# v spread into the state's buffer by way of DRAM, with the first pair of rows by TensorE

### What does this kernel compute?

```python
r, k, v = (xr @ Wr.T), (xk @ Wk.T), (xv @ Wv.T)     # each (b, l, 32 heads, 8)
def step(s, rkvw):                                  # s: (b, h, i, j), scanned over the tokens
    r_t, k_t, v_t, w_t = rkvw
    a = k_t[..., :, None] * v_t[..., None, :]
    out = jnp.einsum('bhi,bhij->bhj', r_t, u * a + s)
    s = a + w_t[..., :, None] * s
    return (s, out)
```

### What does the change do?

For groups 0 to 2, vT is stored once to a DRAM buffer, and after that store has landed six transfers read it from there, each row repeated eight times, into `wkv`, in whole rows of 2,048 bytes that begin on a multiple of 64 bytes (the buffer is shifted by 15 elements; the last element of a row falls on the next row's first, which `state_in` writes). The first pair of rows comes from TensorE by `spread`, as all rows of group 3 did and do. The order of the rows j is 0, 2, 4, 6, 1, 3, 5, 7. The lists of steps of TensorE, ScalarE, VectorE and GpSimd are new throughout, the PSUM banks too; TensorE's has `spread.0.0`, `spread.0.1` and `spread.0.2` in addition. Of the lists only these three new steps with their neighbours are shown.

```diff
 BY_DMA = GROUPS - 1
+SETS_PE = 1
+ROW = 16
+J_AT = [0, 2, 4, 6, 1, 3, 5, 7]
 ORDER, "pe":
+    kvr.0.0:1 decay_in.0.0:7 kvr.1.0:1 spread.0.0:73 decay_out.0.0:1 kvr.2.0:7
+    kvr.0.1:3 scores.1.2:1064 scores_rest.1.2 decay_in.0.1:3 spread.0.1:15 kvr.1.1:3
+    kvr.0.2:0 scores.1.3:6257 scores_rest.1.3 decay_in.0.2:4 kvr.1.2:6 spread.0.2:75
...
 def by_pe(n):
-    return max(n - BY_DMA, 0)
+    return SET * SETS_PE * min(n, BY_DMA) + S2 * max(n - BY_DMA, 0)
+def sent(j, n):
+    return n < BY_DMA and j >= SET * SETS_PE
...
-        wkv = sb("wkv", P, S2, HALF * GB, SEQ)
+        wkv_rows = sb("wkv", P, ROW + S2 * HALF * T)
+        wkv = wkv_rows[:, ROW - 1:ROW - 1 + S2 * HALF * T].rearrange("p (j c t) -> p j c t", j=S2, t=SEQ)
+        v_rows = nc.dram_tensor("v_rows", (BY_DMA, P, HALF * T), F32).ap()
...
             def spreads(n):
                 sp.wait_ge(s_kvr_ev, 3 * n + 1)
-                for j in range(S2):
+                sp.dma_start(v_rows[n], in_line(vT, n)).then_inc(s_v_stored, 16)
+                sp.wait_ge(s_v_stored, 16 * n + 16)
+                for q in range(SETS_PE, SETS):
                     if old(n):
-                        sp.wait_ge(s_wkv_mm, S2 * (old(n) - 1) + j + 1)
-                    row = 32 * (j % RJ) + j // RJ * HH
-                    rows_ = in_line(vT, n)[row:row + HH, 0:HALF * width(n) - 1].unsqueeze(1).broadcast_to([HH, S2, HALF * width(n) - 1])
-                    sp.dma_start(lines(wkv[:, j], n)[:, 1:], rows_).then_inc(s_spread[j // SET], 16)
+                        sp.wait_ge(s_wkv_mm, S2 * (old(n) - 1) + min(SET * (q + 1) + 1, S2))
+                    row = 32 * (J_AT[SET * q] % RJ) + J_AT[SET * q] // RJ * HH
+                    first = ROW + SET * q * HALF * T
+                    for k in range(SET):
+                        at = row + 2 * 32 * k
+                        rows_ = v_rows[n, at:at + HH, :].unsqueeze(1).broadcast_to([HH, S2, HALF * T])
+                        sp.dma_start(wkv_rows[:, first + k * HALF * T:first + (k + 1) * HALF * T], rows_).then_inc(s_spread[q], 16)
...
             def spread(q, n):   # (and wkv_sum alike: J_AT[j] for j)
-                    at = slice(32 * (j % RJ), 32 * (j % RJ) + 32)
-                    sel = C_SEL + j // RJ * P
+                    at = slice(32 * (J_AT[j] % RJ), 32 * (J_AT[j] % RJ) + 32)
+                    sel = C_SEL + J_AT[j] // RJ * P
...
             def kvr_out(i, n):
                 if old(n) and i == 0:
-                    for q in range(SETS):
-                        act.wait_ge(s_spread[q], 16 * SET * by_dma(old(n)))
-                    if by_pe(old(n)):
-                        act.wait_ge(s_vb_mm, S2 * by_pe(old(n)))
+                    act.wait_ge(s_v_stored, 16 * by_dma(old(n)))
+                    act.wait_ge(s_vb_mm, by_pe(old(n)))
...
             def state_in(q, n):
-                if n < BY_DMA:
+                if sent(SET * q, n):
                     act.wait_ge(s_spread[q], 16 * SET * (n + 1))
...
             def kv(j, n):
-                if n < BY_DMA:
+                if sent(j, n):
                     dve.wait_ge(s_spread[j // SET], 16 * SET * (n + 1))
                     v.tensor_tensor(line, line, k, ALU.mult).then_inc(s_kv, 1)
                 else:
-                    dve.wait_ge(s_vb_mm, S2 * by_pe(n) + j + 1)
+                    dve.wait_ge(s_vb_mm, by_pe(n) + j + 1)
```

More of the change, by code:

```diff
@@ L113 @@
-    spread.3.3:64 kvr.2.3:1 bonus.0.3:6 mix.4.3:4 wkv_sum.0.3:1 ffn_gate.0.2:2 wkv_sum.1.3 wkv_sum.2.3 wkv_sum.3.3
-    heads_turn.0.3:6 gate_in.0.3:4 y_turn.0.3:0 ffn_value.0.2:6 wkv_out.0.3:0 norm_turn.4.3:0 ffn_key_last.0.3:06
-    ffn_gate.0.3:0 ffn_value.0.3:6""",
+    warm.0.0:0 warm.1.0:1 warm.2.0:0 warm.3.0:1 norm_turn.0.0:0 warm.4.0:1 key.0.0:2 query.0.0:1 norm_turn.0.1:0
+    scores.0.0:2345 scores_rest.0.0 key.0.1:0 value.0.0:3 query.0.1:4 probs_turn.0.0:3 probs_turn.1.0:5 weigh.0.0:34
@@ new lines @@
+    weigh.1.0 probs_turn.2.0:5 probs_turn.3.0:0 weigh.2.0 weigh.3.0 scores.0.1:0521 scores_rest.0.1 attended_turn.0.0:4
+    key.1.0:3 attention_out.0.0:2 value.1.0:4 value.0.1:2 probs_turn.0.1:1 norm_turn.1.0:3 query.1.0:1 probs_turn.1.1:2
+    scores.1.0:3506 scores_rest.1.0 weigh.0.1:17 probs_turn.2.1:2 probs_turn.3.1:3 weigh.1.1 weigh.2.1 weigh.3.1 key.1.1:6
+    probs_turn.4.0:1 attended_turn.0.1:7 weigh.4.0:14 attention_out.0.1:3 probs_turn.5.0:7 probs_turn.6.0:0 probs_turn.7.0:2
+    weigh.5.0 weigh.6.0 weigh.7.0 attended_turn.1.0:1 norm_turn.1.1:4 attention_out.1.0:2 query.1.1:4 value.1.1:2
@@ new lines @@
+    scores.1.1:4610 norm_turn.2.0:7 scores_rest.1.1 mlp_up.0.0:3 mlp_up.1.0:6 mlp_up.2.0:4 mlp_up.3.0:6 mlp_down.0.0:0
+    mlp_down.1.0 mlp_down.2.0 mlp_down.3.0 probs_turn.4.1:6 probs_turn.5.1:4 probs_turn.6.1:2 probs_turn.7.1:0
+    norm_turn.0.2:6 weigh.4.1:43 weigh.5.1 weigh.6.1 norm_turn.3.0:0 query.0.2:6 weigh.7.1 lora_in.0.0:0 attended_turn.1.1:3
+    mix.0.0:4217 mix.4.0:3 attention_out.1.1:0 kvr.0.0:1 decay_in.0.0:7 kvr.1.0:1 spread.0.0:73 decay_out.0.0:1 kvr.2.0:7
+    norm_turn.2.1:1 key.0.2:3 value.0.2:6 mlp_up.0.1:7 mlp_up.1.1:1 mlp_up.2.1:3 mlp_down.0.1:7 mlp_up.3.1:1 scores.0.2:3602
@@ new lines @@
+    scores_rest.0.2 mlp_down.1.1 bonus.0.0:1 wkv_sum.0.0:4 wkv_sum.1.0 wkv_sum.2.0 wkv_sum.3.0 gate_in.0.0:3
+    heads_turn.0.0:0 key.1.2:4 mlp_down.2.1 value.1.2:2 mlp_down.3.1 probs_turn.0.2:4 y_turn.0.0:6 probs_turn.1.2:0
+    weigh.0.2:41 probs_turn.2.2:3 wkv_out.0.0:0 probs_turn.3.2:7 weigh.1.2 weigh.2.2 weigh.3.2 norm_turn.3.1:7
+    attended_turn.0.2:4 norm_turn.4.0:1 attention_out.0.2:7 lora_in.0.1:1 ffn_key.0.0:7 mix.0.1:1403 norm_turn.1.2:6
+    mix.4.1:5 query.1.2:1 kvr.0.1:3 scores.1.2:1064 scores_rest.1.2 decay_in.0.1:3 spread.0.1:15 kvr.1.1:3 ffn_value.0.0:4
@@ new lines @@
+    norm_turn.0.3:3 decay_out.0.1:1 probs_turn.4.2:2 kvr.2.1:7 probs_turn.5.2:3 ffn_gate.0.0:5 probs_turn.6.2:1
+    probs_turn.7.2:2 weigh.4.2:60 weigh.5.2 weigh.6.2 weigh.7.2 key.0.3:7 attended_turn.1.2:0 query.0.3:6
+    attention_out.1.2:5 bonus.0.1:7 scores.0.3:6021 scores_rest.0.3 value.0.3:5 gate_in.0.1:6 norm_turn.2.2:0 wkv_sum.0.1:3
+    wkv_sum.1.1 mlp_up.0.2:0 mlp_up.1.2:7 mlp_up.2.2:2 mlp_up.3.2:7 mlp_down.0.2:0 wkv_sum.2.1 wkv_sum.3.1 mlp_down.1.2
+    heads_turn.0.1:3 mlp_down.2.2 probs_turn.0.3:6 probs_turn.1.3:7 mlp_down.3.2 probs_turn.2.3:7 probs_turn.3.3:6
@@ new lines @@
+    weigh.0.3:52 weigh.1.3 weigh.2.3 weigh.3.3 y_turn.0.1:3 key.1.3:6 norm_turn.3.2:2 attended_turn.0.3:3 wkv_out.0.1:5
+    attention_out.0.3:3 lora_in.0.2:6 value.1.3:3 mix.0.2:6524 norm_turn.1.3:7 norm_turn.4.1:0 query.1.3:6 kvr.0.2:0
+    scores.1.3:6257 scores_rest.1.3 decay_in.0.2:4 kvr.1.2:6 spread.0.2:75 mix.4.2:6 decay_out.0.2:7 probs_turn.4.3:4
+    kvr.2.2:5 ffn_key.0.1:7 probs_turn.5.3:4 weigh.4.3:20 probs_turn.6.3:5 probs_turn.7.3:3 weigh.5.3 weigh.6.3 weigh.7.3
+    ffn_gate.0.1:6 attended_turn.1.3:0 bonus.0.2:2 attention_out.1.3:3 wkv_sum.0.2:6 ffn_value.0.1:7 gate_in.0.2:3
@@ new lines @@
+    norm_turn.2.3:0 wkv_sum.1.2 mlp_up.0.3:5 mlp_up.1.3:0 mlp_up.2.3:4 wkv_sum.2.2 wkv_sum.3.2 mlp_down.0.3:2
+    heads_turn.0.2:6 mlp_down.1.3 mlp_up.3.3:4 mlp_down.2.3 y_turn.0.2:6 mlp_down.3.3 wkv_out.0.2:6 norm_turn.3.3:6
+    norm_turn.4.2:6 lora_in.0.3:2 mix.0.3:6734 ffn_key.0.2:2 kvr.0.3:7 decay_in.0.3:4 spread.0.3:72 kvr.1.3:4
+    decay_out.0.3:3 spread.1.3:46 spread.2.3:70 kvr.2.3:2 spread.3.3:76 bonus.0.3:0 wkv_sum.0.3:6 wkv_sum.1.3 ffn_gate.0.2:7
+    wkv_sum.2.3 wkv_sum.3.3 mix.4.3:0 heads_turn.0.3:2 gate_in.0.3:0 ffn_value.0.2:6 y_turn.0.3:7 wkv_out.0.3:7
@@ L136 @@
[L136 to L139, removed]
+    query_out.0.1 probs_out.0.0 probs_out.1.0 probs_exp.2.0 probs_exp.3.0 probs_out.2.0 probs_out.3.0 attended.0.0
@@ new lines @@
+    key_out.1.0 probs_exp.0.1 norm.1.0 probs_out.0.1 normed.1.0 value_out.0.1 probs_exp.1.1 query_out.1.0 probs_exp.2.1
+    probs_exp.3.1 probs_out.1.1 probs_out.2.1 probs_out.3.1 value_out.1.0 probs_exp.4.0 probs_out.4.0 attended.0.1
+    probs_exp.5.0 probs_exp.6.0 probs_exp.7.0 probs_out.5.0 probs_out.6.0 probs_out.7.0 norm.1.1 attended.1.0 normed.1.1
+    key_out.1.1 query_out.1.1 norm.2.0 normed.2.0 gelu.0.0 gelu.1.0 value_out.1.1 gelu.2.0 probs_exp.4.1 gelu.3.0
+    probs_exp.5.1 norm.0.2 probs_exp.6.1 probs_exp.7.1 probs_out.4.1 probs_out.5.1 state_in.0.0 probs_out.6.1 probs_out.7.1
@@ new lines @@
+    normed.0.2 normed.3.0 lora_out.0.0 attended.1.1 kvr_out.0.0 decay_tanh.0.0 kvr_out.1.0 norm.2.1 decay_exp.0.0
+    query_out.0.2 state_in.1.0 state_in.2.0 kvr_out.2.0 normed.2.1 key_out.0.2 gelu.0.1 state_in.3.0 value_out.0.2 gelu.1.1
+    gelu.2.1 gelu.3.1 square.0.0 key_out.1.2 probs_exp.0.2 probs_exp.1.2 gate_tanh.0.0 probs_exp.2.2 probs_out.0.2 y_out.0.0
+    probs_out.1.2 probs_exp.3.2 probs_out.2.2 probs_out.3.2 normed.3.1 attended.0.2 normed.4.0 lora_out.0.1 norm.1.2
+    normed.1.2 norm.0.3 query_out.1.2 kvr_out.0.1 decay_tanh.0.1 state_in.0.1 ffn_square.0.0 kvr_out.1.1 value_out.1.2
@@ new lines @@
```

(80 more changed lines are left out.)

89 lines of the change are left out of this document (2 added, 87 removed).

### What does the profiler show before the change?

The page is one execution under the profiler, slowest core; times in us unless marked ns, Lnnn a source line. Parts: engine busy times, 40 slices in busy tenths (PEclk is TensorE's granted clock), DMA queues, the critical chain, the costliest instruction groups (busy, mean ns, idle before and its releaser), DMA issues. The chain is left out here.

```text
span 360.9 us, 6233 instructions
## 1 busy us (share of the span) xinstructions
PE 310.1 (86%) x2330; PEld 233.8 (65%) x2330; DVE 255.4 (71%) x527; ACT 170.3 (47%) x349; POOL 111.0 (31%) x117
## 2 busy tenths in 40 slices
PE   7888898999994998899799999869899859787645
PEld 3667786787683777767587787656677627343434
DVE  3277695465716999849689998886797863797641
ACT  2684876794434524944436775525444131402111
POOL 4055660462540043169211421670330005101000
PEclk9999999999998799999899999996999967959878
DMA  7786300100098000003840000097000000000000
GB/s 216 222 306 206 122 2 0 31 1 2 2 107 126 3 0 15 15 3 34 126 75 31 2 1 3 8 113 112 2 0 32 0 0 0 1 2 0 29 1 29
DMA packets 9677, 17.84 MB, mean 49 GB/s; under 512 B 2224, under 2 KB 8624, under 8 KB 9136
## 3 DMA queue, kind: packets, MB, share of 16 engines
q1 hardware_dynamic: 9648, 17.46, 22.4%
HBM read 10.13 MB, written 1.05 MB: 31 GB/s over the span
## 5 line engine op out<-in xcount | busy, mean ns | idle before, releaser
L621 PE MATMUL bank<-hT,W 128*128 128x256 f32 x224 | 55.4, 398 | 6.2 <-ACT k_bd L981 4.7
L621 PEld LDWEIGHTS bank<-hT,W 128*128 128x128 f32 x224 | 43.3, 198 | 16.5 <-ACT k_bd L981 5.1
L1508 POOL TENSOR_TENSOR probs<-probs,mask1b 128x512 f32<-128x512 f32 x16 | 21.6, 1369 | 61.9 <-DVE probs L1217 61.9
L1348 DVE TENSOR_TENSOR_SCAN wkv<-dec,wkv 128x512 f32<-128x512 f32 x32 | 38.4, 1223 | 2.2 <-ACT dec L1051 2.2
L621 PE MATMUL bank<-xm,W 128*128 128x256 f32 (+1 forms) x144 | 38.2, 415 | 0.9 <-POOL xm L1525 0.9
L1525 POOL TENSOR_TENSOR xm<-xm,xe 128x512 f32<-128x512 f32 x20 | 24.7, 1255 | 30.4 <-DVE xm L1311 30.4
L621 PEld LDWEIGHTS bank<-xm,W 128*128 128x128 f32 (+1 forms) x144 | 27.4, 199 | 9.6 <-issue 4.2
L621 PE MATMUL bank<-W,hidden 128*128 128x256 f32 x128 | 30.0, 382 | 0.0
L1217 DVE TENSOR_TENSOR probs<-bank,mask 128x512 f32<-128x512 f32 x32 | 20.7, 681 | 12.7 <-PE bank L621 7.4
L1228 DVE TENSOR_TENSOR probs<-probs,row_max 128x512 f32<-128x512 f32 x32 | 27.2, 861 | 0.4
L621 PEld LDWEIGHTS bank<-W,hidden 128*128 128x128 f32 x128 | 23.7, 190 | 5.6 <-issue 2.7
(11 more groups left out here) (131 smaller groups left out, 585.7 us busy)
## 6 DMA issues: line engine op xcount, KB each, us to landing
wkv<-vT SPq DMA_DIRECT2D x24, 255.5 KB, 7.4
W<-weights_dram SPq DMA_DIRECT2D x1, 2048.0 KB, 8.3
W<-weights_dram SPq DMA_DIRECT2D x2, 1024.0 KB, 4.9
W<-weights_dram SPq DMA_DIRECT2D x1, 1280.0 KB, 7.4
x_in<-x_in_dram SPq DMA_DIRECT2D x4, 256.0 KB, 2.9
ctx_in<-ctxT_dram SPq DMA_DIRECT2D x4, 256.0 KB, 3.3
out_dram<-result SPq DMA_DIRECT2D x4, 256.0 KB, 2.1
W<-weights_dram SPq DMA_DIRECT2D x1, 768.0 KB, 5.5
```

The source lines that it names most:

```text
L621: return nc.tensor.matmul(o, lhsT, rhs, start=start, stop=stop, **kw)
L1348: v.tensor_tensor_scan(line, lines(dec, n), line, 0.0, ALU.mult, ALU.add).then_inc(s_scanned, 1)
L1508: g.tensor_tensor(pr, pr, mask_of(a, n, mask1b, mask2b), ALU.add).then_inc(s_biased[n % 2], 1)
```

### What were the times without the change?

| what | before |
|---|---|
| median of three runs | 359.43 us |
| the profiled execution: its time, its span | 362.73 us, 360.9 us |
| TensorE busy | 310.1 us (86%) |
| VectorE busy | 255.4 us (71%) |
| ScalarE busy | 170.3 us (47%) |
| GpSimd busy | 111.0 us (31%) |
| mean granted TensorE clock | 0.933 |
| store of 256 KB to DRAM (`out_dram<-result`), issue to landing | 2.1 us |
| load of 2048 KB from DRAM (`W<-weights_dram`), issue to landing | 8.3 us |
| one `scan` / one `prod` on VectorE (by the window that holds group 0) | 1.22 us / 0.67 us |

### What did the forecast say?

TensorE (86% busy) and VectorE (71%) together were taken to hold the kernel. 359.4 - 5.5 (group 0) - 2.5 (groups 1 and 2) + 2 (six matmuls) = 353.4 us; predicted 353.5 us, range 346 to 362 us.

### What happened to the run time?

New time over old: 0.966, so faster.

The changed kernel takes 347.31 us (median of four runs, 346.09 to 348.7) against 358.85 us for the kernel before beside it: a ratio of 0.966, 95% interval 0.958 to 0.974. It is 11.5 us faster. The two profiled executions differ by a little more, 360.9 us of span against 346.1 us, because the one of before lies above its median.

A forecast was written before the change was run, and what follows sets the result against it.

The forecast's parts named there:

- VectorE's waits of 10.55 us on transfers in group 0: Group 0's recurrence: VectorE waits three times for transfers, 6.09, 3.02 and 1.44 us, and the change takes this away.
- can start near 101 us: Group 0: two matmuls of 0.64 us make the first rows, so VectorE starts near 101 us instead of 105.90.
- has at most 4.7 us of idle time to give: Group 0, 98 to 131 us: TensorE is busy 28.32 of 33 us, which limits the gain to 5.5 us.
- and perhaps 2 us by a fuller clock: Group 0, 98 to 131 us: granted clock 0.90; a fuller one might give 2 us within the 5.5 us gain.
- Groups 1 and 2 lose only about 2.4 us: Groups 1 and 2: VectorE's transfer waits beyond group 0, of 12.9 us over all three; gain put at 2.5 us.
- Six more matmuls, of which 2 us are counted: TensorE: six added matmuls of 0.64 us, 3.8 us in all, counted as a cost of 2 us.
- The rival: Other layer's steps stall 5 us in each of three groups, only 8 us won: 366.5 us; slower by over 2%: 0.11.

### Why was the prediction right in direction and short in size?

The main cause of the 11.5 us is that two matmuls on TensorE make two of the eight rows of each group, so that two transfers fewer stand ahead of the others. With that alone, the old lists of steps and the old transfers kept, the kernel took 349.0 us against 364.24 us for the kernel before beside it, a ratio of 0.959; with the two transfers still made, to a buffer that nobody reads, it took 360.31 us, a ratio of 1.001 (0.997 to 1.005) to the kernel before. With the pair alone the later rows landed earlier and ScalarE's small `state_in`, which copies the state's first elements and may do so only after a transfer, no longer waited for them (17.4 us before, none; 2.5 us with the whole change). So TensorE was no longer held behind ScalarE, where it had stood still for 4.68, 2.50 and 3.02 us (10.2 us) in the kernel before. The two parts that the change adds to this, the way by DRAM and the new lists, bring nothing measurable beside it: without the first the kernel took 347.58 us (0.967), without the second 348.44 (0.971), where the whole change had 0.966.

- **The change takes away VectorE's waits of 10.55 us on transfers in group 0: right.** VectorE started at 100.62 us in place of 105.90 and waited for no transfer again. The estimate of a start near 101 us held.
- **What is won is that VectorE "can start near 101 us", because the first pair comes from TensorE: wrong mechanism.** With the first pair as early but all eight transfers made, nothing was won (1.001). The third row came at 105.88 us with the pair alone and at 111.30 us with the two spare transfers ahead of it, and that is what the gain hangs on.
- **TensorE "has at most 4.7 us of idle time to give" in group 0, "and perhaps 2 us by a fuller clock", so 5.5 us are won there: the numbers were near, by luck, since the reading was not right.** Those 4.7 us were a single stall of 4.68 us behind ScalarE, not slack to be filled, and 4.8 us at a clock of 0.50 followed it. With the pair alone, the stretch from the first group's vT to the second's shrank by 4.2 us. With the whole change, the recurrence of group 0 ended 7.5 us earlier (its last products ended at 121.6 us in place of 129.1), 0.8 us of it because vT came earlier.
- **"Groups 1 and 2 lose only about 2.4 us", put at a gain of 2.5 us: this is the step that failed.** It looked at VectorE's waits alone. ScalarE waited 3.14 and 6.75 us for transfers in these groups, and TensorE 2.50 and 3.02 us behind it. With the pair alone these two stretches shrank by 3.1 and 7.3 us. Of the 7.3 us, 3.4 were idle time of TensorE and 3.9 busy time, at a mean clock of 0.95 in place of 0.88; part of that clock was lost right behind the stall (0.65 to 0.67 from 243 to 253 us), part in a later stretch behind a wait for VectorE, which the runs do not explain. The row that would have told stands in the view of vT from which the prediction took VectorE's 12.9 us, one line above it: ScalarE on the transfers, 17.4 us.
- **Six more matmuls, of which 2 us are counted: not settled.** No run has the matmuls with all else equal. With the matmuls and all transfers made the time did not change (1.001), but TensorE's three longest stalls behind ScalarE fell from 10.2 to 8.1 us there, so the matmuls may have cost about those 2 us.
- **The rival, stalls of 5 us in each group by the new order and its two more banks (366.5 us; its own terms give 366.4): did not come.** With the whole change TensorE's longest stall between the first vT and the last was 2.2 us, behind VectorE. With the new lists but the old transfers and no pair, the ratio was 0.985, not above 1.

The largest chance, 0.48, stood on a change within 2%; the measured one is 3.4% (2.6 to 4.2%), which had 0.41. The 5.9 us forecast against 11.5 us measured is thus mostly the missed half of the wait, ScalarE's and what TensorE paid for it, in idle time and in clock.

What stays open is why the other single parts are worth so much less than the pair. The way by DRAM alone (0.989) and the new lists with the new row order alone (0.985) cut the sum of VectorE's and ScalarE's waits by about half (30.3 us to 15.8 and 16.1) and won about a third and nearly half of what the change won. The sums of waits order the runs only roughly: with the spare transfers ScalarE waited less (10.3 us) than in the kernel before and nothing was won. TensorE's stalls behind ScalarE of over 1.5 us, between 96 and 290 us, order them better, if not exactly: 10.2 us in the kernel before, 9.5 with `state_in` later in ScalarE's list (0.992), 8.1 with the spare transfers (1.001), 5.9 with the new lists alone (0.985), 4.2 with the way by DRAM alone (0.989), 2.5 with both but no pair (0.979), and none in the four kernels with the pair and no spare transfers (0.959 to 0.971).

### What carries over to other kernels?

When an engine works through a list in order, a tiny step that waits for a transfer holds back everything behind it, also the work of other stages. Look for who waits for the transfer on every engine, then for who waits for that engine, before a wait is priced by the engine that does the most work. And when transfers run in a queue, ask what each one costs those behind it: here making two rows on another engine paid by the six that landed sooner (0.959), and moving the waiting step alone mostly moved the stall (0.992).
